# A fused GNN and mixture-of-experts kernel: adjacency product one step later, GpSimd's and ScalarE's lists reordered in the mixing stage

## What was changed

The product with the adjacency matrix and the store of the sparse row go from lag 6 to lag 7, and both engines get one step more at the end. GpSimd makes the sparse row between its gathers and its sums instead of behind the sums. In ScalarE's list the copy of the turned tile (lag 4) goes ahead of the indices and the scaling, the mask (lag 6) goes behind the normalised tile, and the deviation of y (lag 2) goes ahead of the normalised tile.

```diff
@@ GpSimd
                         if x := at(0):
                             mixer.gather(pool, *x)
+                        if x := at(6):
+                            t, s = x
+                            wait_tile(pool, S["masked"], t)
+                            nc.gpsimd.tensor_tensor(WK[:, s, :], WK[:, s, :], HD[:, s, :], ALU.mult).then_inc(S["sparse"], 1)
                         if x := at(1, True):
                             t, s, r = x
                             wait_tile(pool, S["x_ready"], t, TU)
                             mixer.add(pool, nc.gpsimd, t, s, r, H[:, s, :])
-                        if x := at(6):
-                            t, s = x
-                            wait_tile(pool, S["masked"], t)
-                            nc.gpsimd.tensor_tensor(WK[:, s, :], WK[:, s, :], HD[:, s, :], ALU.mult).then_inc(S["sparse"], 1)
@@ SyncE
-                        if x := at(6):
+                        if x := at(7):
                             t, s = x
                             wait_tile(sp, S["sparse"], t)
                             hs_stores.store(sp, rows_of(hs_dram, t), WK[:, s, :], s)
...
-                    tile_steps(sp, step, 6, peeled=IT)
+                    tile_steps(sp, step, 7, peeled=IT)
@@ ScalarE
                         if x := at(3):
                             x_norm.deviation(act, *x)
+                        if x := at(4):
+                            t, s = x
+                            wait_tile(act, S["turned"], t)
+                            nc.scalar.activation(nT[:, s, :, :].rearrange("p k n -> p (k n)"), ps_n[:, 0:D], ACT.Copy).then_inc(S["nT_ready"], 1)
                         if x := at(0):
                             mixer.indices(act, *x)
                         if x := at(1, True):
                             mixer.scale(act, *x)
-                        if x := at(6):
-                            t, s = x
-                            act.wait_ge(S["replaced"], t * 4 + 4)
-                            nc.scalar.activation(WK[:, s, :], WK[:, s, :], ACT.Relu, bias=minus_one[:], scale=-2.0 ** -126).then_inc(S["masked"], 1)
-                        if x := at(4):
-                            t, s = x
-                            wait_tile(act, S["turned"], t)
-                            nc.scalar.activation(nT[:, s, :, :].rearrange("p k n -> p (k n)"), ps_n[:, 0:D], ACT.Copy).then_inc(S["nT_ready"], 1)
+                        if x := at(2):
+                            y_norm.deviation(act, *x)
                         if x := at(3):
                             t, s = x
                             wait_tile(act, S["mean_ready"], t)
                             nc.scalar.activation(N3[:, s, :], tile_of(X, t), ACT.Identity, bias=mr[:, s:s + 1],
                                                  scale=x_norm.inverse(s)).then_inc(S["n_ready"], 1)
-                        if x := at(2):
-                            y_norm.deviation(act, *x)
+                        if x := at(6):
+                            t, s = x
+                            act.wait_ge(S["replaced"], t * 4 + 4)
+                            nc.scalar.activation(WK[:, s, :], WK[:, s, :], ACT.Relu, bias=minus_one[:], scale=-2.0 ** -126).then_inc(S["masked"], 1)
@@ TensorE
-                        if x := at(6):
+                        if x := at(7):
                             t, s = x
                             wait_tile(pe, S["sparse"], t)
                             for h in range(K2):
...
-                    tile_steps(pe, step, 6, peeled=IT)
+                    tile_steps(pe, step, 7, peeled=IT)
```

## The computation

```python
# end of the expert layer: mix the two chosen experts' rows, normalise, add to x
moe = jnp.sum(topk_w[..., None] * sel, axis=2)
y = x + moe
x = x + ((y - mu) / jnp.sqrt(var + EPS) * gamma + beta)
...
# graph layer on feat = layernorm(x), 256 features, MAXK = 32
h_self = feat @ W_self
h_neigh = feat @ W_neigh
h_sparse = _maxk(h_neigh, MAXK)        # keep the 32 largest of each row
msg = h_sparse[src]
summed = segment_sum(msg, dst)
out = h_self + summed / jnp.maximum(deg, 1.0)[:, None]
```

## Where the time went without the edit

| what | value |
|---|---|
| time, median of 3 runs | 1448.7 us (1447.77 to 1450.69) |
| the profiled execution's own time | 1450.47 us |
| its span | 1448.6 us |
| granted TensorE clock, mean | 0.877 |
| busy share PE, DVE, ACT, POOL | 78%, 55%, 29%, 53% |
| mixing stage | about 779 to 954 us of the span |
| VectorE busy, 850 to 880 us | 27.88 of 30 us |
| GpSimd, TensorE, ScalarE busy, same stretch | 22.11, 21.02, 16.95 us |

### Profiler output for the unedited kernel

The page is one execution under the profiler, slowest core; times in us unless marked ns, Lnnn a source line. Parts: engine busy times, 40 slices in busy tenths (PEclk is TensorE's granted clock), DMA queues, the critical chain, the costliest instruction groups (busy, mean ns, idle before and its releaser), DMA issues. The chain is left out here.

```text
span 1448.6 us, 27123 instructions
## 1 busy us (share of the span) xinstructions
PE 1130.0 (78%) x7233; PEld 966.1 (67%) x7234; DVE 795.3 (55%) x2652; ACT 418.6 (29%) x1302; POOL 764.1 (53%) x844
## 2 busy tenths in 40 slices
PE   1598989888998479999994667748888897498870
PEld 0498888888887368999993333327767786387660
DVE  7457888878646632111113799937776344733335
ACT  3202222221223134444443555540000001344330
POOL 6677777777600042222223677447667772077770
PEclk9959999999999589999997899965599895689995
DMA  5655555555400149999994222143333442433337
GB/s 179 175 137 147 141 140 143 144 144 136 121 12 12 73 164 332 350 355 349 345 346 147 66 88 88 55 155 108 104 98 113 117 118 69 134 112 96 95 98 270
DMA packets 186769, 220.01 MB, mean 152 GB/s; under 512 B 69103, under 2 KB 148503, under 8 KB 186382
## 3 DMA queue, kind: packets, MB, share of 16 engines
q1 hardware_dynamic: 148240, 125.81, 27.0%
q0 software_dynamic: 32352, 87.30, 20.5%
q10 hardware_dynamic: 6046, 5.40, 1.2%
HBM read 187.33 MB, written 32.19 MB: 152 GB/s over the span
## 5 line engine op out<-in xcount | busy, mean ns | idle before, releaser
L774 POOL DMA_INDIRECT O0G<-n_rows,src_tab x260 | 268.2, 1032 | 90.0 <-issue 87.6
L774 POOL DMA_INDIRECT O1G<-sparse_rows,src_tab x188 | 181.0, 963 | 76.0 <-issue 62.4
L793 PE MATMUL O0ps_sums<-O0OH,O0G 128*128 128x80 f32 x1040 | 145.6, 300 | 10.9 <-DMA O0G<-n_rows,src_tab 8.8
L793 PEld LDWEIGHTS O0ps_sums<-O0OH,O0G 128*128 128x128 f32 x1040 | 138.8, 215 | 15.7 <-issue 11.0
L2067 DVE TENSOR_TENSOR e0ys<-e0ps_y,NR 128x256 f32<-128x256 f32 x64 | 27.2, 425 | 215.4 <-PE e0ps_y L1989 215.4
L1930 POOL DMA_INDIRECT e0xs<-token_rows,e0idx x60 | 56.8, 947 | 159.8 <-ACT e0idx L2016 159.2
L793 PEld LDWEIGHTS O1ps_sums<-O1OH,O1G 128*128 128x128 f32 x752 | 118.4, 244 | 17.8 <-issue 15.5
L793 PE MATMUL O1ps_sums<-O1OH,O1G 128*128 128x80 f32 x752 | 119.2, 328 | 13.4 <-DMA O1G<-sparse_rows,src_tab 7.2
L1975 PE MATMUL e0ps_h<-e0xT,e0W 128*128 128x128 f32 x1024 | 126.8, 278 | 0.0
L1975 PEld LDWEIGHTS e0ps_h<-e0xT,e0W 128*128 128x128 f32 x1024 | 121.6, 195 | 0.1
L1989 PE MATMUL e0ps_y<-e0W,e0hidT 128*128 128x256 f32 x512 | 120.9, 379 | 0.0
(11 more groups left out here) (377 smaller groups left out, 2424.5 us busy)
## 6 DMA issues: line engine op xcount, KB each, us to landing
e0W<-in_L_ffn_w SPq DMA_DIRECT2D x128, 512.0 KB, 5.8
O0EA<-in_edge_attr SPq DMA_DIRECT2D x97, 128.0 KB, 2.9
expert_out<-e0ys SPq DMA_DIRECT2D x64, 128.0 KB, 5.2
O0G<-n_rows,src_tab POOLq DMA_INDIRECT x260
e1W_all<-in_L_ffn_w SPq DMA_DIRECT2D x16, 256.0 KB, 5.5
n_rows<-NR SPq DMA_DIRECT2D x5, 640.0 KB, 3.3
token_rows<-O0N SPq DMA_DIRECT2D x25, 128.0 KB, 2.7
m0own<-token_rows SPq DMA_DIRECT2D x25, 128.0 KB, 2.2
```

The costliest lines, as they stand in the source:

```text
L774: pool.indirect_dma_start(out=self.G[:, s, k, :], out_offset=None, in_=self.rows_dram, in_offset=bass.IndirectOffsetOnAxis(ap=src_tab[:, g ...
L793: last = nc.tensor.matmul(self.ps[o % 2][0:rows.shape[1], half * P:half * P + WINDOW], rows, self.OH[:, h, k, 0:WINDOW], start=(k == 0), s ...
```

## Timing with the edit

New time over old: 1.0096, so slower.

The changed kernel takes 1463.76 us (median of 10 runs, 1454.84 to 1467.47) against 1449.16 us for the kernel before in 10 runs next to it. The ratio is 1.0096, with a 95% interval of 1.0071 to 1.0122: slower by about 14 us, where 1442.0 us was forecast. The profiled execution took 1457.35 us, with a span of 1455.5 us; it is one of the shorter ones.

The account below looks back on a forecast made before the run. VectorE was taken to bound the mixing stage at 5.97 us a step; 1448.7 - 5.7 (0.3 us in about 19 long adds) - 1 (filling) = 1442.0 us, between 1438.0 and 1448.5, chance 0.69 faster.

Parts of the forecast that it names:

- VectorE sets the pace: Mixing stage: VectorE is busy nearly all of a 5.97 us step; product, ScalarE's copies and the store are off that path.
- the collision is what can move: VectorE's add into X takes 0.47 us alone, 0.94 us in most uses, waiting for GpSimd's first sum; 5.7 us gain.
- the add would have started already: Steady steps: gathers and the GpSimd operation behind come about 0.3 us later, near 903.05, after the add's start at 902.84.
- The gather's tail: Steady steps: a gather's end may still hold up the add a little, so 0.3 us a step was taken.
- GpSimd's new order costs only later sums: Sparse row (0.72 us) ahead of the sums delays their results by that and 0.3 us; next statistics barely have them in time.
- the strongest way to no gain: Sparse row or later gathers hold the add's path: step stays 5.97 us, 1447.7 us, or 1451.5 us with a second collision.
- The filling steps: Start of the mixing stage: VectorE stood 1.11 us for ScalarE's copy of X behind a product holding TensorE; 1 us gain.
- The drain: End of the mixing stage: VectorE's own chain, said to keep its time.
- the product moved by a step buys nothing by itself: Steady steps: the product is off VectorE's path, so the moved matmuls alone gain nothing.
- The rival: Follow-up's rival, GpSimd's list put back: ScalarE's order delays gathers and lowers the product's clock; kernel stays near 1463 us; no chance given.

## Afterwards

### Why the prediction was wrong

The forecast was 1442.0 us, about 7 us faster; the change made the kernel slower by a factor of 1.0096 (1.0071 to 1.0122), 1449.16 to 1463.76 us.

**The main cause.** VectorE paces this stage, and in each step one of its instructions, the add of the normalised row into X with two inputs in SBUF, meets GpSimd's two-input instructions. The changed kernel has two of these in a row at that point, the product that makes the sparse row and the first of the two sums of a tile's rows, and the add waits for both: 1.75 us at the median against 0.94 before and 0.47 when alone, 15.3 us more over 25 adds. The steady step went from 5.97 to 6.77 us and the mixing stage from 173.8 to 184.7 us. With the sparse row made to wait until the add is done, every order of the diff kept, the add took 0.47 us and the kernel 1440.5 us, 22 us less (each against the kernel before in runs next to it). With only a wait between the sparse row and the first sum, it took 1447.4 us.

**That VectorE sets the pace: right.** In the changed kernel none of its idle time between 820 and 925 us was for another engine, and the step grew by what the add grew.

**That the collision is what can move: right, and the largest term.** The forecast gave it 5.7 us of gain, 0.3 us in each of 19 steps; the 25 adds took 15.3 us more, and the 18 steps from the seventh add to the last 14.3 us more.

**That the add would have started already and most of its 0.47 us of waiting would go: the step that failed.** Two things were wrong in it. First the size: the gathers start about 0.27 us later against VectorE's list, as said (the turned tile's copy stands ahead of the indices), but the second gather took 1.00 us instead of the 1.14 us it takes in most steps of the kernel before, so the GpSimd instruction behind it moved by only 0.13 us, from 0.08 us ahead of the add's start to 0.05 us behind it. The lead was forecast as about 0.2 us. In the kernel before, another VectorE instruction with two SBUF inputs (line 2293) was still running when that gather started:

```profile
901.38 0.47 DVE L2293 SCALAR_TENSOR_TENSOR NR<-NR,mymv,ln_rows 128x256 f32<-128x256 f32 x1
...
901.59 1.14 POOL L2107 DMA_INDIRECT m0Y<-expert_out,m0gidx  x1 [0.30 <-issue]
```

In the changed kernel the gather comes just behind the end of that instruction (896.63 against 896.64 us) and takes 1.00 us. Second, the rule: an add that starts 0.05 us ahead of the sparse row does not get the path. All 16 adds of the changed kernel that started 0.03 to 0.08 us ahead of it waited, and with a lead of 0.12 to 0.16 us, given by swapping two small copies of ScalarE, the add won 7 of 14 times. Against the first sum as the next instruction the same 0.05 us did win, 15 of 15 times: with GpSimd's list alone put back, the kernel took 1438.4 us, ratio 0.9941 (0.9919 to 0.9962). The gather's tail, for which the forecast kept back 0.17 us a step, cost nothing in those 15. So the forecast's mechanism is right for the diff without GpSimd's part, and wrong for what stands next to the add. Its number would have been near there (6.7 us forecast, 8.7 us measured), but partly by luck: the steady steps gave 4.2 us instead of 5.7, and the filling 4.6 us instead of 1.

**That GpSimd's new order costs only later sums: wrong.** It was priced as 0.72 us of delay to the sums, which VectorE never waited for. What it did was to put a second two-input instruction right behind the first, with no wait between them; the two sums have a wait between them (the second reads the first), and that was where the add got in before. A wait put between the sparse row and the first sum brought the add down to 1.07 us.

**That the strongest way to no gain is a step of 5.97 us or a second collision of 0.2 us, 1451.5 us: named, but mis-sized.** A second instruction ahead of the add costs 0.81 us a step, four times that. It could have been priced from GpSimd's 0.72 us for one such instruction: whoever waits for one may wait for the next as well.

**The filling steps: right in direction.** 1 us was forecast; the stage up to the seventh add is 2.1 us shorter, and 4.6 us shorter with GpSimd's list put back. With GpSimd's list alone changed it was 0.9 us longer, so the gain comes from the later product, from ScalarE's order or from both; the runs do not part them. The drain, forecast as unchanged, is 1.3 us shorter.

**That the product moved by a step buys nothing by itself in the steady steps: not tested alone, and the result hides what it may be worth.** In the kernel before, with only the sums made to wait for the add, the add fell to 0.47 us in each step and the kernel still got slower, 1453.3 us: sparse row, product at lag 6, transposes, ScalarE's copy, deviation of y and VectorE's reciprocal followed one another in a ring of 6.39 us. With the product a step later and ScalarE's new order VectorE did not wait for ScalarE, and the same kind of wait gave 1440.5 us.

**The rival, that ScalarE's order and the lower clock cost: not so.** TensorE's granted clock did fall. Between 850 and 880 us the kernel before and then the changed one show (length, busy us of PE, PEld, DVE, ACT and POOL, granted clock, DMA share, GB/s):

```profile
850.00:880.00 30.00, 21.02 (x61) 10.08 (x60) 27.88 (x107) 16.95 (x55) 22.11 (x26) 1.00 0.29 89
```

```profile
850.00:880.00 30.00, 21.38 (x56) 11.17 (x55) 28.26 (x90) 13.98 (x47) 19.20 (x23) 0.87 0.28 83
```

A share of 0.87 is a mixture of the levels of 2.4 and 1.2 GHz: at 901.16 us TensorE had stood 2.85 us for ScalarE's copy, and from 901 to 904 us the granted clock was 0.65, against 1.00 in the 3 us before. The kernel before has 0.47 us in that place and a clock of 1.00. VectorE did not wait for any of it, and with ScalarE's and TensorE's changes kept and GpSimd's undone the kernel had the lowest time of all. The longer step alone does not lower the clock: the kernel before with the sums made to wait had steps of 6.39 us and a clock of 1.00 in the same stretch, with 0.47 us of standing.

**What stays open.** Of the 14.6 us between the medians, the stage of the profiled executions shows 10.9 us. Why the add beats the first sum but not the sparse row at the same recorded lead, and why in the kernel before with GpSimd's order alone (1448.6 us) it slipped in between the two when it started 0.08 us behind the sparse row, is not settled by the records. In the changed kernel an add that started 0.05 to 0.08 us behind it still waited for both (1.63 to 1.66 us). The last pair of timelines below says that the recorded start of a GpSimd instruction is not the moment from which it can hold an add; that may be why a lead read from the records decides so little.

### What to carry to other kernels

Where VectorE paces a loop, list each of its instructions with two SBUF inputs and see what GpSimd runs beside it; count all GpSimd instructions that follow each other without a wait, not only the one that the records show next to it. Do not rest a gain on a lead of 0.1 us between two engines: give the order by a semaphore, and look at what that wait holds behind it, as the same kind of wait brought 22 us in one arrangement and cost 6 us in the other. A diff of several reorderings is worth taking apart even if it loses as a whole: here the part without GpSimd's list gained 9 us.

### What the runs showed of the hardware

- An add of 128x256 float32 with two inputs in SBUF takes 0.47 us alone, 0.94 us behind one GpSimd instruction of 0.73 us, 1.75 us behind two, and a GpSimd instruction of 0.72 us takes 0.99 us when the add is ahead of it. In each of these waits the add ends 0.28 to 0.30 us after the end of the last GpSimd instruction that it waited for. Maxima, replacements and statistics, with one input, kept their 0.40 to 0.43 us beside the same instructions. The Trainium skill, SBUF — State Buffer, "Who interferes with whom", says that a VectorE instruction with two SBUF inputs contends with a GpSimd one that reads SBUF, through a lock held for the whole instruction; the traces agree. It also says that whoever issues first gets it. By recorded starts the traces do not agree: the add started 0.05 us first and waited 1.75 us.
- An add that starts inside a gather's issue can be held until that issue ends, but the issue alone does not do it. In the kernel before, while the stage fills:

```profile
793.00 1.17 POOL L2107 DMA_INDIRECT m0Y<-expert_out,m0gidx  x1 [0.30 <-issue]
...
793.62 0.91 DVE L2300 SCALAR_TENSOR_TENSOR X<-NR,myrs,X 128x256 f32<-128x256 f32 x1
794.20 0.91 POOL L2127 TENSOR_TENSOR NR<-m0Y,m0own 128x256 f32<-128x256 f32 x1
```

The same place in the kernel before with only the first sum made to wait for the add:

```profile
787.52 1.17 POOL L2107 DMA_INDIRECT m0Y<-expert_out,m0gidx  x1 [0.30 <-ACT m0Y L2120]
...
788.14 0.48 DVE L2300 SCALAR_TENSOR_TENSOR X<-NR,myrs,X 128x256 f32<-128x256 f32 x1
788.72 0.73 POOL L2127 TENSOR_TENSOR NR<-m0Y,m0own 128x256 f32<-128x256 f32 x1
```

Both adds start 0.62 us into the gather, and both sums 0.58 us after the add. Only where the sum had nothing left to wait for was the add held, so a sum that stands ready behind a gather holds an add before its own record starts. In all the runs seven adds started 0.33 to 0.63 us before the end of a gather with a two-input instruction right behind it that was not made to wait for the add; they took 0.68 to 0.98 us and ended 0.35 to 0.36 us after the gather. Adds that started 0.75 us or more before that end took 0.48 us.
- The other way round, a gather is longer where a VectorE instruction with two SBUF inputs is already running when it starts. In the eight kernels of this case the gathers of the mixing stage took 0.99 to 1.04 us without such an overlap and 1.07 to 1.25 us where that instruction still had 0.20 to 0.37 us to run, and each of these ended about 0.88 us after that instruction (1.14 us with 0.26 us left, 1.20 us with 0.32 us). One exception: a gather that started 0.04 us after the start of such an instruction took 1.00 us.
